# The third norm by batches of tiles, beside the cross attention's output product

## The diff under test

The norm after the cross attention runs in three batches of tiles (0 to 3, 4 to 7, 8 and 9), each with its own scales, norm, transposes, eviction and split. TensorE issues products 0 to 6, the first batch's transposes, products 7 to 9, and the other two batches. Each feature block has its own PSUM bank for the transposes and its own fp32 buffer (`xs32`), so that no buffer is shared by two blocks. VectorE normalises tile 8 alone, ScalarE the nine others. VectorE splits the first batch after tile 8's sum, and the other two at the end. `z2`, `h2` and `x1b` move to other places in memory. GpSimd splits the weights of `UP3` after the last features are split, and `x1b` is loaded after the last transposes. Functions that nothing uses any more are removed.

```diff
-Z2_DVE = 6
+Z2_DVE = NT - 2
-        z2 = view(R3, F32, NT, D, parts=TP)
-        x1b = z2
-        h2 = pair(R1)
+        z2 = view(QKV, F32, NT, D, parts=TP)
+        x1b = view(R1, F32, NT, D, parts=TP)
+        h2 = pair(R3)
@@ SyncE
-            sp.wait_ge(zT_done, 16)
+            sp.wait_ge(zT_done, 24)
             sp.dma_start(x1b[0:FULL], x1_d[0:FULL]).then_inc(x1_in, 16)
@@ GpSimd
             pool.wait_ge(accT_done, TBASE["CRO"] + NT)
+            pool.wait_ge(zT_dve, 24)
             split(UP0 + 3)
@@ TensorE
-            def to_features(z, done_before):
-                for m in range(KD):
-                    if m >= 2:
-                        pe.wait_ge(zT_act, done_before + m - 1)
-                    for t in range(NT):
-                        at0 = (m % 2) * ACC + (t // 4) * 512 + (t % 4) * TP
-                        last = nc.tensor.transpose(PS[:, at0:at0 + TP], z[:, t, m * 128:(m + 1) * 128], ident[0:TP, 0:TP])
-                    last.then_inc(zT_done, 1)
+            def crossed(i):
+                hi, lo = split_weights(CRO)
+                pe.wait_ge(accT_free, TBASE["CRO"] + i + 1)
+                for k in range(KD):
+                    for j, (v, w) in enumerate(((at_[0], hi), (at_[0], lo), (at_[1], hi))):
+                        last = mm_(PS[0:TP, (i % 2) * ACC:(i % 2) * ACC + D], v[:, k, TP * i:TP * (i + 1)], w[:, k, :],
+                                   start=(k == 0 and j == 0), stop=(k == KD - 1 and j == 2))
+                last.then_inc(accT_done, 1)
+            def turned_sums(i):
+                s, e = BATCHES[i]
+                pe.wait_ge(z2_act, min(e, Z2_DVE) + max(e - Z2_DVE - 1, 0))
+                if e > Z2_DVE:
+                    pe.wait_ge(z2_ready, 1)
+                for m in range(KD):
+                    if i:
+                        pe.wait_ge(zT_act, 12 + KD * (i - 1) + m + 1)
+                    for t in range(s, e):
+                        at0 = TURN_BANKS[m] + TP * (t - s)
+                        last = nc.tensor.transpose(PS[:, at0:at0 + TP], z2[:, t, m * 128:(m + 1) * 128], ident[0:TP, 0:TP])
+                    last.then_inc(zT_done, 1)
-            token_product("CRO", [CRO], at_)
-            pe.wait_ge(z2_ready, 1)
-            pe.wait_ge(z2_act, 1)
-            to_features(z2, 12)
-            pe.wait_ge(zT_act, 16)
-            pe.wait_ge(zT_dve, 16)
+            pe.wait_ge(w_split, CRO + 1)
+            for i in range(7):
+                crossed(i)
+            turned_sums(0)
+            for i in range(7, NT):
+                crossed(i)
+            turned_sums(1)
+            turned_sums(2)
+            pe.wait_ge(zT_act, 24)
+            pe.wait_ge(zT_dve, 24)
@@ ScalarE
-            root(rstd[:, :], rstd[:, :])
-            act.wait_ge(nmr_ready, 4)
-            for t in range(Z2_DVE, NT):
-                last = a_(z2[:, t, :], x2[:, t, :], ACT.Identity, scale=rstd[:, t:t + 1], bias=nmr[:, t:t + 1])
-            last.then_inc(z2_act, 1)
-            scaled_features(12, (4, 5))
-            act.wait_ge(zT_dve, 16)
+            for i in range(3):
+                last_norm(i)
+                last_features(i)
+            act.wait_ge(zT_dve, 24)
+            def last_norm(i):
+                s, e = BATCHES[i]
+                root(rstd[:, s:e], rstd[:, s:e])
+                act.wait_ge(nmr_ready, i + 4)
+                for t in range(s, e):
+                    if t != Z2_DVE:
+                        a_(z2[:, t, :], x2[:, t, :], ACT.Identity, scale=rstd[:, t:t + 1], bias=nmr[:, t:t + 1]).then_inc(z2_act, 1)
+            def last_features(i):
+                s, e = BATCHES[i]
+                for m in range(KD):
+                    act.wait_ge(zT_done, 12 + KD * i + m + 1)
+                    a_(xs32[m][:, TP * s:TP * e], PS[:, TURN_BANKS[m]:TURN_BANKS[m] + TP * (e - s)], ACT.Identity,
+                       scale=norms[:, 4, m:m + 1], bias=norms[:, 5, m:m + 1]).then_inc(zT_act, 1)
@@ VectorE
-            summed_up("CRO", x2, lambda i: 1.0 / WS, x2)
-            dve.wait_ge(std_ready, 6)
-            inverse_root(rstd[:, :], var[:, :])
-            means()
-            normalised(z2, x2, range(Z2_DVE)).then_inc(z2_ready, 1)
-            for m in range(KD):
-                b = m % 2
-                dve.wait_ge(zT_act, 12 + m + 1)
-                link(v.tensor_copy(h2[0][:, m, :], y32[b]))
-                v.tensor_tensor(h2[1][:, m, :], y32[b], h2[0][:, m, :], ALU.subtract).then_inc(zT_dve, 1)
+            def last_scales(i):
+                s, e = BATCHES[i]
+                link(v.tensor_scalar(var[:, s:e], mv[:, s:e, 1], EPS, None, ALU.add))
+                v.tensor_copy(rstd[:, s:e], var[:, s:e]).then_inc(var_ready, 1)
+                dve.wait_ge(std_ready, i + 6)
+                inverse_root(rstd[:, s:e], var[:, s:e], newton[:, s:e])
+                v.scalar_tensor_tensor(nmr[:, s:e], mv[:, s:e, 0], -1.0, rstd[:, s:e], ALU.mult, ALU.mult).then_inc(nmr_ready, 1)
+            def split_sums(i):
+                s, e = BATCHES[i]
+                at = slice(TP * s, TP * e)
+                for m in range(KD):
+                    dve.wait_ge(zT_act, 12 + KD * i + m + 1)
+                    link(v.tensor_copy(h2[0][:, m, at], xs32[m][:, at]))
+                    v.tensor_tensor(h2[1][:, m, at], xs32[m][:, at], h2[0][:, m, at], ALU.subtract).then_inc(zT_dve, 1)
+            for i in range(NT):
+                link(sum_tile("CRO", x2, lambda t: 1.0 / WS, x2, i))
+                for b in range(3):
+                    if i == BATCHES[b][1] - 1:
+                        last_scales(b)
+                if i == 8:
+                    split_sums(0)
+            v.tensor_scalar(z2[:, Z2_DVE, :], x2[:, Z2_DVE, :], mv[:, Z2_DVE, 0:1], rstd[:, Z2_DVE:Z2_DVE + 1], ALU.subtract,
+                            ALU.mult).then_inc(z2_ready, 1)
+            split_sums(1)
+            split_sums(2)
```

More of the change, by code:

```diff
@@ L1138, in read_features @@
                         a_(y32[b], PS[:, b * ACC:b * ACC + N], fn, scale=scale, **extra).then_inc(accF_read, 1)
-            def scaled_features(base, *norm):
-                for m in range(KD):
-                    b = m % 2
[L1144 to L1152, removed]
+            def last_norm(i):
[7 more added lines that the diff above has]
+                s, e = BATCHES[i]
+                for m in range(KD):
+                    act.wait_ge(zT_done, 12 + KD * i + m + 1)
+                    a_(xs32[m][:, TP * s:TP * e], PS[:, TURN_BANKS[m]:TURN_BANKS[m] + TP * (e - s)], ACT.Identity,
+                       scale=norms[:, 4, m:m + 1], bias=norms[:, 5, m:m + 1]).then_inc(zT_act, 1)
             act.wait_ge(qb_ready, 1)
@@ L1307, in base_table @@
                 link(v.tensor_tensor(grouped, grouped, each, ALU.subtract))
[L1309 to L1326, removed]
             def sum_tile(name, dst, scale, x, i):
@@ L1335, in sum_tile @@
                 return v.bn_aggr(mv[:, i, :], stat[:, i, :])
[L1337 to L1342, removed]
             def inverse_root(y, x, tmp=newton[:, :]):
@@ L1510, in _ @@
                         split_turned(1, m)
[L1512 to L1516, removed]
             dve.wait_ge(r_pool, 1)
```

## The program it belongs to

```python
x = x + gnn(layernorm(x), edge_index, edge_attr_3, ...)     # x: 1250 x 512
x = x + ffn(layernorm(x)[None], ...)[0]

def ffn(x, ...):                                            # T = 1250, D = 512, H = 8
    idx_s, idx_t = router(x)                                # one expert of 4 for each branch
    spatial_out = spatial_experts(ln(x, norm_s), idx_s)     # attention
    temporal_out = temporal_experts(ln(x, norm_t), idx_t)   # causal attention, plus its input
    fused = cross_mha(spatial_out, temporal_out)            # attention, then o @ out_w.T + out_b
    x = x + fused
    h2 = ln(x) * norm_mlp_w + norm_mlp_b                    # the third norm
    return x + (gelu(h2 @ mlp_w1.T + mlp_b1) @ mlp_w2.T + mlp_b2)
```

## Baseline

| what | value |
|---|---|
| median of 3 runs | 1605.08 us |
| profiled execution | 1605.26 us (span 1603.5 us) |
| TensorE matmul busy | 1458.6 us (91%) |
| VectorE busy | 1082.0 us (67%) |
| ScalarE busy | 800.7 us (50%) |
| GpSimd busy | 398.4 us (25%) |
| chain that ended last | TensorE 66%, VectorE 16%, issue 9%, ScalarE 5% |
| 1357.4 to 1364.6 us: TensorE, VectorE, ScalarE busy | 0.01, 6.21, 3.14 us |
| 1364.6 to 1372.1 us: TensorE, VectorE, ScalarE busy | 7.43, 3.42, 3.27 us |
| 1372.1 to 1381.8 us: TensorE, VectorE, ScalarE busy | 0.00, 9.16, 3.27 us |

### Profiler output for the unedited kernel

One profiled execution on the slowest core, in us unless ns is written; L12 is line 12 of the kernel. 1 busy time (PEld: TensorE's weight loads), 2 busy tenths in 40 slices (PEclk: granted clock), 3 DMA queues, 4 the chain that ended last, 5 costly groups with the idle time before them and its releaser, 6 DMA issues.

```text
span 1603.5 us, 37689 instructions
## 1 busy us (share of the span) xinstructions
PE 1458.6 (91%) x15322; PEld 889.3 (55%) x15322; DVE 1082.0 (67%) x1606; ACT 800.7 (50%) x1099; POOL 398.4 (25%) x233
## 2 busy tenths in 40 slices
PE   4978799499999999899999989999999997799898
PEld 3756567254556565554455655446565564455565
DVE  6699966365888887463788749569889865565200
ACT  4369833221877878412467651237878781222000
POOL 2030032250122112540011134411211226584000
PEclk9989999699999999999999999999999999799999
DMA  4000041220000000020000000310000002401000
GB/s 123 1 1 2 9 113 53 79 79 1 2 2 2 2 2 2 28 86 1 2 2 2 2 28 27 90 34 2 2 2 2 2 2 68 101 27 53 13 26 26
DMA packets 12237, 44.20 MB, mean 28 GB/s; under 512 B 3693, under 2 KB 3943, under 8 KB 8646
## 3 DMA queue, kind: packets, MB, share of 16 engines
q1 hardware_dynamic: 10775, 39.47, 8.3%
q10 hardware_dynamic: 1308, 2.56, 0.7%
HBM read 34.35 MB, written 7.68 MB: 26 GB/s over the span
## 4 chain that ended last, share of the span: by engine, by line
PE 66%; DVE 16%; issue 9%; ACT 5%; PEld 1%; DMA 1%; POOL 1%; DVEq 0%; ACTq 0%; SPq 0%; POOLq 0%
PE PS L726 18%; PE PS L759 8%; PE PS L851 7%; PE PS L868 7%; PE PS L741 5%; DVE arena L1431 4%; PE PS L927 4%; PE PS L771 4%; DVE arena L1573 3%; PE PS L931 3%; PE PS L929 3%; ACT arena L1180 2%; PE PS L853 2%; DVE arena L1563 1%; POOL arena L571 1%
## 5 line engine op out<-in xcount | busy, mean ns | idle before, releaser
L726 PE MATMUL PS<-arena 128*128 128x512 f16 (+1 forms) x1728 | 316.7, 346 | 30.6 <-DVEq L1542 16.6
L1573 DVE TENSOR_REDUCE arena<-PS 128x2 f32<-128x1024 f32 (+7 forms) x316 | 313.0, 997 | 32.6 <-PE PS L868 25.2
L1171 ACT ACTIVATE arena<-PS 128x1024 f32<-128x1024 f32 (+4 forms) x324 | 266.4, 822 | 113.0 <-PE PS L853 82.4
L571 POOL TENSOR_TENSOR arena<-arena 128x708 f16<-128x708 f32 (+9 forms) x81 | 136.3, 1683 | 687.6 <-ACT arena L1180 687.6
L1563 DVE TENSOR_TENSOR arena<-arena 128x708 f16<-128x708 f32 (+7 forms) x243 | 239.5, 986 | 61.7 <-ACT arena L1180 59.0
L1180 ACT ACTIVATE arena<-arena 128x1024 f16<-128x1024 f32 (+4 forms) x324 | 275.4, 851 | 0.0
L726 PEld LDWEIGHTS PS<-arena 128*128 x1728 | 170.6, 99 | 176.2 <-issue 42.1
L927 PEld LDWEIGHTS PS<-arena 128*128 128x128 f16 (+1 forms) x2040 | 183.1, 97 | 122.0 <-issue 90.5
L927 PE MATMUL PS<-arena 128*128 128x65 f16 (+1 forms) x2040 | 220.2, 195 | 24.9 <-DVE arena L1608 13.8
L851 PE MATMUL PS<-arena 64*128 64x354 f16 (+8 forms) x1944 | 218.3, 330 | 2.3 <-ACT arena L1188 2.1
L929 PE MATMUL PS<-arena 128*128 128x64 f16 (+1 forms) x2040 | 217.8, 192 | 0.0
(11 more groups left out here) (216 smaller groups left out, 1639.5 us busy)
## 6 DMA issues: line engine op xcount, KB each, us to landing
arena<-x_spill SPq DMA_DIRECT2D x2, 2240.0 KB
arena<-in_tm_w SPq DMA_DIRECT2D x4, 1024.0 KB, 4.8
arena<-in_up_w SPq DMA_DIRECT2D x4, 1024.0 KB, 4.9
arena<-in_dn_w SPq DMA_DIRECT2D x4, 1024.0 KB, 4.9
x_spill<-arena SPq DMA_DIRECT2D x4, 896.0 KB
arena<-in_sp_w SPq DMA_DIRECT2D x3, 1024.0 KB, 5.0
arena<-in_cr_w SPq DMA_DIRECT2D x3, 1024.0 KB, 4.9
out<-arena SPq DMA_DIRECT2D x10, 250.0 KB
```

What stands on the lines that cost most here:

```text
L726: last = mm_(PS[:, b * ACC + s:b * ACC + e], w[:, k, ds(m * 128, 128)], v[:, k, s:e], start=(k == 0 and i == 0), stop=(k == KD - 1 and i = ...
L1171: a_(e32[u % 3][0:rows_, :, 0:e - s], PS[0:rows_, at:at + 1024].rearrange("p (h c) -> p h c", h=2)[:, :, 0:e - s], ACT.Exp).then_inc(S["ex ...
L1573: v.tensor_reduce(part_max[g % 2][0:rows_, :, t - CHUNKS[c][0], r], PS[0:rows_, at0:at0 + 1024].rearrange("p (h c) -> p h c", h=2)[:, :, 0 ...
```

## Expected

The TensorE-bound FFN waits on the norm chain, where VectorE's queue is the path; its operations summed in order start the FFN at 1379.3 instead of 1381.8, 2.5 us earlier, giving 1602.6 us, range 1598.3 to 1606.2.

## On the chip

About level: a run takes 0.2% less time than it did.

The changed kernel took 1600.64 us (median of 20 runs, 1598.04 to 1603.42) beside 1604.32 us for the kernel before (20 runs, 1600.82 to 1606.6). The ratio is 0.998, with a 95% interval of 0.9973 to 0.9987: a gain, and a small one. The profiled execution took 1601.31 us, with a span of 1599.5 us. From the first matmul of the cross output product to the FFN's first, the stretch that the change edits, its trace has 49.16 us where the kernel before had 52.20: 3.0 us less. The product itself began 0.73 us earlier (1328.88, it was 1329.61), ahead of all that the change edits.

What follows compares the result with a forecast made beforehand.

Steps and rivals of the forecast that it cites:

- VectorE's queue as the path: From product 6 to the FFN, VectorE's operations in program order set the time; the FFN starts at 1379.3, not 1381.8.
- tile 7's sum: VectorE's sum for tile 7 of the cross output product, forecast to move from 1352.26 to about 1357.5.
- The halves: VectorE's split operations before the FFN: first batch four times 1.05 us, ending at 1367.7; third batch 0.66 us each.
- The second and third scales: Small VectorE operations of the later norm batches, forecast to end at 1361.9 (held to 1359.75) and 1371.5.
- GpSimd holding the scales: Scales fall into GpSimd's second and third splits; the first, ready at about 1343.55, wait until 1346.65.
- The wait of product 6: In the cross output product, tile 4's sum is late behind the first scales, so product 6 starts 2.2 us late.
- the clock and the transposes: Between products 6 and 7, 16 transposes cost some 3 us; a clock drop entered only as the rival on products 7 to 9.
- a rival on products 7 to 9: Waits and transposes drop TensorE's clock; products 7 to 9 take 5.2 us, not 2.6; about 1610 us; chance of slower 0.10.

## Review

### Why the prediction was right, and what it left out

**The main cause.** The gain comes from the moved fourth split, not from the overlap of the norm with the product. With the kernel before and one edit, GpSimd's fourth weight split waiting for the last features, the time was 1598.93 us beside 1604.58, a ratio of 0.997 (0.9958 to 0.9983), while the whole change gave 0.998 (0.9973 to 0.9987). With the norm in batches and the split at its old place it took 1607.66 us, 1.0021 times before (1.0011 to 1.003). The split's subtraction on GpSimd had held a VectorE subtraction of 1.46 us for 5.21 us, in the middle of the chain from the norm to the FFN; with the split moved it took 1.46, and from the cross output product's first matmul to the FFN's first it was 48.48 us instead of 52.20.

**Where the overlap's gain went.** Beside the moved split alone, the batches shorten the tail between the cross output product and the FFN from 20.68 us to 15.38, by 5.3 us; and they lengthen that product from 27.80 to 33.78 us, by 6.0 us. Of the 6.0, 2.4 are a wait of TensorE on tile 4's sum, ahead of the seventh token tile's matmuls (product 6), 1.9 the half clock of most of that product (4.46 us for 2.6), and the rest the 16 transposes in between. The wait is GpSimd's doing: its second split held a four-column operation of the scales for 3.47 us. With the second split begun only after the first scales and the third only after the last features, that operation took 0.17 us, no product waited, the ten products took 29.50 us and the whole stretch 44.85, 3.6 us under the moved split alone. So the overlap is worth something in its own stretch, once nothing collides with its small operations; in the time of the whole kernel it did not show (1599.32 us beside 1598.93), as GpSimd's later splits then held up the down product.

**Time and size: right.** The forecast was 1602.6 us, 2.5 under the time of before, most likely within 0.3%, and the chips gave 3.7 less by the medians. In the two traces the stretch that the prediction added up gave 3.0; the other 0.7 is the earlier start of the product, which it had not forecast.

**VectorE's queue as the path: right.** The sum followed VectorE's operations in program order: tile 7's sum at about 1357.5, the FFN's start at 1379.3. They came at 1357.59 and 1378.04 in a run whose product began 0.73 us earlier than before, so at 1358.3 and 1378.8 by the same count: 0.8 us late and 0.5 early. The halves, put at 1.05 us for 500 columns and 0.66 for 250, measured 1.05 and 0.66. The second and third scales, put at 2.1 us each, took 1.8 and 1.7.

**GpSimd holding the scales: right.** The wait of product 6 was put at 2.2 us and measured 2.37. The second scales were to be held for 0.6 us by GpSimd's third split; they fell on its very end and were held for under 0.1 (0.24 for 0.17).

**The step that failed: the clock and the transposes.** The sum let product 6 run at full speed, and kept the half clock for a rival on products 7 to 9. It came on product 6 (4.46 us), behind the wait, and products 7 to 9 took 7.93 us for 36 matmuls, at full clock. The transposes were put at some 3 us and delayed the next product by 1.74: the 40 transposes of the kernel before, which took 7.43 us, had run at a clock of 0.59, these at 1.00. The two errors, 1.9 too little and 1.3 too much, cancel in part, and with 0.2 more of wait they make the 0.8 us by which tile 7's sum was late. The shorter scales and the shorter hold, 1.3 us together, then took that back: that the sum came within half a microsecond is in part luck.

**The rival's price.** The rival with products 7 to 9 at half clock added their 7.8 us whole and ended at about 1610 us. By the prediction's own queue, VectorE's scales and halves would have taken up more than half of that; an estimate from its own terms is some 3.3 us, about 1606.

**What the prediction did not ask.** It counted both parts in one sum and never priced the moved split alone. The row of 5.21 us for a subtraction of 1.46 was in the trace of the kernel before, and the prediction named it: 3.75 us to be had, more than the 2.5 it forecast for everything. That would have shown the batches as a loss of about a microsecond as written; in the stretch it measured 0.7 (49.16 us beside 48.48).

**What the skill's page makes of the hold.** The Trainium skill, "SBUF — State Buffer", section "SBUF: two separate sides", calls the ports that VectorE and GpSimd share an exclusive lock: who starts first has it for the whole instruction, and those of VectorE's operations that need it are the ones in a two-port mode and, against a GpSimd operation that reads SBUF, the ones with two SBUF inputs. This case agrees: a scalar operation on four columns in SBUF, a cast of 500 columns and a two-input subtraction of 1250, begun beside a GpSimd subtraction (3.47, 4.27 and 5.21 us), ended 0.02, 0.28 and 1.32 us after it, and VectorE's sums out of PSUM and its statistics took 0.69 us beside the same GpSimd line.

### What to carry to other kernels

When a change has two parts, price each alone from the rows before adding them: a small operation that takes many times its usual length beside another engine's long one was the larger part here. Before chopping a chain into batches beside a product, see what runs on GpSimd at the times where the small VectorE operations will fall, for here an operation of 0.17 us cost what was left of GpSimd's. And moving GpSimd's work is not free: follow its queue to its end, for here two splits moved out of one chain came down on another, with 3.9 us more of waiting, a hundred microseconds later.

### What the runs showed of the hardware that was not expected

A wait of 2.37 us in the midst of a product at full clock was followed by 12 matmuls that ran mostly at half of it: 4.46 us where 12 take 2.6, a granted clock of 1.00 in the wait, 0.50 from 1.3 us into these matmuls, and 1.00 again behind them. Where no product waited (second split begun after the first scales, third after the last features) the clock stayed at 1.00.

GpSimd's operations of one input hold VectorE as its subtraction does: with the split at its old place, two of 1.9 to 2.1 us held a cast and a subtraction of 500 columns, which take 0.41 and 0.68, for 2.12 and 2.24 us. Between each two of GpSimd's operations one of VectorE's came to its end, and the next was held again. And GpSimd's subtraction itself was longer where it met these operations, 4.36 us instead of 4.06.
